# The opening of a two-layer decoder and its cosine stage: loads by another queue, a square root, and zero tiles on TensorE

## Chip, cores and metric

The kernel runs on one core of one Trainium2 chip. The metric is device time of one execution in microseconds (us): before the change 787.95 us, the median of three runs (786.38 to 789.19). The engines are named as in the profile: PE (TensorE matmul) and PEld (its weight loads), DVE (VectorE), ACT (ScalarE), POOL (GpSimd) and SP (SyncE, which issues DMAs); ACTq and SPq are the sequencers of ACT and SP at work on a DMA issue.

## What is computed

Sixteen sequences of 128 tokens with 128 features go through two pre-norm layers, all in f32. Each part adds to `x`:

```python
x = x + _L0_attn_ref(_layernorm(x), ...)            # causal self-attention, 16 heads of 8
x = x + _L0_xattn_ref(_layernorm(x), ctx_768, ...)  # cross-attention, 16 heads of 8
x = x + _L0_ffn_ref(_layernorm(x), ...)             # 8 experts, 2 per token
x = x + _L1_attn_ref(_layernorm(x), ...)            # attention over the batch, 16 heads of 64
x = x + _L1_xattn_ref(_layernorm(x), ctx_768, ...)  # cosine stage
x = x + _L1_ffn_ref(_layernorm(x), ...)             # quantised gated MLP
```

The layer norm is `(x - mean) / sqrt(var + 1e-5)` over the features. The part that the change touches late in the kernel is

```python
v = jnp.einsum('bsd,hd->bsh', visual_features, Wv) + bv
t = jnp.einsum('bsd,hd->bsh', text_features, Wt) + bt
dots = jnp.einsum('bih,bjh->bij', v, t)
denom = jnp.maximum(vn[:, :, None] * tn[:, None, :], EPS)   # vn, tn: norms of the rows of v and t
return dots / denom
```

## The kernel before

The program is a sequence of blocks with a barrier of all engines between them. In each block every engine has an instruction list written out by hand, and the engines wait on semaphores; nothing reorders a list. Two blocks matter here.

**`layer0_attentions`** holds the self-attention (tiles 0 to 15, one per sequence) and the cross-attention (tiles 16 to 31) in one software pipeline over steps t = -4 to 32. Ahead of the loop stands an opening. ACT issues DMAs for `ident` and `signs` (L616, L617) and then the seven loads of `AttentionWeights.load` (L149 to L158: two weight matrices of 256 KB, then `wv`, `upperf`, `sidef`, `wo`, `bo` of 64 KB each), waits for the first two and copies `ident` into `identb` (L621). SP meanwhile issues the four loads of `x`, four sequences each (L306). DVE takes mean and variance of the first four sequences (`input_statistics(0)`, L659 to L670), ACT forms the inverse root as Ln and then Exp with scale -0.5 (`roots(0, 0)`, L607 and L609), DVE makes one Newton step (`scales(0, 0)`, L677 to L681) and normalises tile 0 into `xn` (L696), and PE transposes it (L432). PE's first instruction waits for `xn`, for `ident` and `signs`, and for all seven weight loads; DVE's copies of the weights (L168) and POOL's addition of the bias (L363) wait for the seven loads too.

In steps -3 and -2 ACT also fills the two constant tiles `row[0]` and `row[1]`, 128 x 2048 each, with -BIG times the identity (`prepare_row`, L612; they lie in `over_xhi` and `over_xlo`), after it has copied PE's results out (L553) and made the four query copies (L567). The semaphore `prepared` counts five such constants: `identb`, `upper` (L636), `side` (L639) and the two rows. PE waits for three of them in step -2; SP waits for all five before it writes the first line of maxima into a row (L303).

**`cosine_block`** works on eight pairs of sequences, u = 0 to 7, in a pipeline of two to three steps. For pair u, DVE normalises two tiles (L1731), PE turns them (L1648, `turn`), ACT copies them to `xt` (L1700), PE projects them to 64 features (L1655, `project`), ACT squares them (L1688, `sq`) and adds the bias (L1690, `vt`), PE sums the squares into two columns of PSUM (L1661, `sums`) and takes the inner products (L1669, `products`), ACT takes the root (L1695), DVE floors and inverts it (L1737, L1740), POOL multiplies by the inverse norms of the text side (L1720), DVE multiplies with the products (L1745), adds to `x` (L1750) and takes statistics for the next norm (L1756, L1759). PE's list has in step u: turn(u+2), project(u+1), sums(u), products(u). DVE's has: normalise(u+3), the multiplication of pair u-1, floor and inverse of u, the addition and statistics of u-1. The sums of odd and even pairs go to PSUM banks 4 and 5; `sums(u)` waits until the root of pair u-2 has been taken.

Of the kernel before, what the change touches and what calls it, by code (L numbers as in the profile page):

```python
# [15 lines left out]
BF16 = mybir.dt.bfloat16  # L16
# [205 lines left out]
def layer0_attentions(nc, M, d):  # L222
# [11 lines left out]
    with ExitStack() as ctx:  # L234
# [45 lines left out]
        with nc.Block() as block:  # L280
# [3 lines left out]
            def _(sp):  # L284
# [20 lines left out]
                for q in range(4):  # L305
                    sp.dma_start(x[:, 4 * q:4 * q + 4, :],  # L306
                                 d["x"][4 * q:4 * q + 4].rearrange("b p d -> p b d")).then_inc(s[f"x{q}"], 16)
                sp.wait_ge(s["prepared"], 5)
                for t in range(FIRST, N):
                    if valid(t + 4, N) and cross(t + 4):  # L310
                        load_context(t + 4)
# [108 lines left out]
            def _(pe):  # L420
# [98 lines left out]
                for t in range(FIRST, N + 1):  # L519
                    if t == -3:  # L520
                        pe.wait_ge(s["masks"], 4)
                    if t == -2:
                        pe.wait_ge(s["prepared"], 3)
# [20 lines left out]
            def _(act):  # L544
# [57 lines left out]
                def roots(k, g):  # L602
# [5 lines left out]
                    wait(act, s[f"ln{k}"], g, plus=1)  # L608
# [9 lines left out]
                M.self_weights.load(act, d, s["weights"])  # L618
                act.wait_ge(s["consts"], 32)
                W = M.self_weights  # L620
                nc.scalar.activation(W.identb[:, :], ident[:, :], ACT.Copy).then_inc(s["prepared"], 1)  # L621
                roots(0, 0)
                for t in range(FIRST, N + 1):
# [24 lines left out]
                    if t in (-3, -2):  # L648
                        prepare_row(t + 3)

            @block.vector
            def _(dve):
# [19 lines left out]
                def scales(k, g):  # L672
# [5 lines left out]
                    wait(dve, s[f"square{k}"], g, plus=1)  # L678
                    nc.vector.tensor_tensor(slope[k][:, :], square[k][:, :], var[:, r], ALU.mult).then_inc(s[f"slope{k}"], 1)
                    wait(dve, s[f"slope{k}"], g, plus=1)  # L680
# [62 lines left out]
                scales(0, 0)  # L743
# [876 lines left out]
def cosine_block(nc, M, d):  # L1620
# [5 lines left out]
    with ExitStack() as ctx:  # L1626
# [3 lines left out]
            limited dot_ps cosine x_done stats aggr""")  # L1630
# [6 lines left out]
        turn_bank, vt_bank, sum_bank, dot_bank = M.bank[0:2], M.bank[2:4], M.bank[4:6], M.bank[6:8]  # L1637
        halves = lambda t: t[:, 0:2 * S].rearrange("p (j s) -> p j s", j=2)

        with nc.Block() as block:  # L1640

            @block.tensor
            def _(pe):
                def turn(u, p):
# [12 lines left out]
                def sums(u, p):  # L1657
                    wait(pe, s["sq"], u, plus=1)
                    wait(pe, s["norm"], u, plus=-1)
# [12 lines left out]
                for u in range(-2, N):  # L1672
                    if valid(u + 2, N):
                        turn(u + 2, u % 2)
                    if valid(u + 1, N):
                        project(u + 1, (u + 1) % 2)
                    if valid(u, N):
                        sums(u, u % 2)
                        products(u, u % 2)

            @block.scalar
            def _(act):
# [9 lines left out]
                def roots(u, p):  # L1692
                    wait(act, s["sum_ps"], u, plus=1)
                    wait(act, s["floored"], u, plus=-1)
                    nc.scalar.activation(norm[p][:, :], sum_bank[p][:, 0:2], ACT.Sqrt).then_inc(s["norm"], 1)  # L1695
# [28 lines left out]
            def _(dve):  # L1724
                scales_on_vector(nc, M, dve, s)
# [505 lines left out]
```

## Time and profile before

| | before |
|---|---|
| median of three runs | 787.95 us (786.38 to 789.19) |
| the profiled execution's own time | 788.09 us |
| span of its trace | 786.3 us |
| PE, PEld busy | 79%, 58% of the span |
| DVE, ACT, POOL busy | 59%, 47%, 34% |
| mean granted TensorE clock | 0.881 of full speed |

The trace covers one execution. Time in it counts from the start of its span. A granted clock of 1.00 is TensorE's level of 2.4 GHz and 0.50 is 1.2 GHz; a mean between the two in a stretch says that the clock changed in it. The busy shares are averages over six parts with different limits, so a change in one place is read from the rows of that place. Matmuls overlap in the pipeline: a row that merges n of them gives the time from the first start to the last end.

### The profile page before, as it was taken

Reading aid. Unit: us, or ns where it says so; the run is one execution under the profiler, and the core shown is the slowest. Engines: PE = TensorE matmul, PEld = TensorE weight load, DVE = VectorE, ACT = ScalarE, POOL = GpSimd, SP = SyncE. Lnnn points to the kernel's source line nnn. Section 1 sums busy time; section 2 is a strip of 40 time slices with the busy share of each in tenths; the row PEclk is TensorE's granted clock in tenths of the full one; section 3 lists DMA queues with packets and bytes.
Section 4 is the critical chain, followed back from the end, with each engine's and each line's share of the span. In section 5 each row is a group of like instructions: output and inputs, shape, how many; then the busy total and the mean of one; then the engine's idle time right before and its main releaser. Section 6 shows DMA issues by size and latency. Waiting matters only on the chain. (4 is left out here: it accounts for less than half of the span.)

```text
span 786.3 us, 16978 instructions
## 1 busy us (share of the span) xinstructions
PE 620.1 (79%) x6347; PEld 453.4 (58%) x6377; DVE 467.1 (59%) x1262; ACT 370.0 (47%) x801; POOL 265.1 (34%) x369
## 2 busy tenths in 40 slices
PE   3799999889999855268999932889999997595775
PEld 1455555555666534236998821666878786363454
DVE  2456565577887857832443427485757573555995
ACT  5576764867767532025444451525253533233342
POOL 3133223443444212750454461031313131144542
PEclk9899999999999995555999975899999999556899
DMA  3023253343122211124566530200000000000000
GB/s 100 2 60 84 66 128 101 91 101 83 39 57 64 67 34 52 52 78 150 194 215 207 198 90 18 85 2 1 3 1 3 1 3 2 1 0 0 1 27 28
DMA packets 53023, 48.95 MB, mean 62 GB/s; under 512 B 10219, under 2 KB 45533, under 8 KB 52685
## 3 DMA queue, kind: packets, MB, share of 16 engines
q1 hardware_dynamic: 46925, 41.09, 17.6%
q0 software_dynamic: 2496, 4.27, 1.7%
q10 hardware_dynamic: 3520, 2.50, 1.2%
q8 instruction: 51, 0.84, 0.4%
q14 instruction: 31, 0.25, 0.1%
HBM read 18.68 MB, written 15.54 MB: 44 GB/s over the span
## 5 line engine op out<-in xcount | busy, mean ns | idle before, releaser
L573 ACT ACTIVATE ptx<-bank 128x512 f32<-128x512 f32 x128 | 66.1, 603 | 88.9 <-PE bank L486 88.8
L1562 POOL COPY ptx<-over_pt 32x512 f32<-32x512 f32 x64 | 38.9, 608 | 138.6 <-DVE over_pt L1532 135.8
L1122 POOL DMA_INDIRECT results<-moe_y,moe_dest x46 | 45.2, 983 | 61.6 <-DVE moe_y L1259 54.6
L727 DVE SCALAR_TENSOR_TENSOR ptx<-ptx,bank 128x512 f32<-128x512 f32 x64 | 41.1, 683 | 26.2 <-PE bank L495 24.4
L386 POOL TENSOR_TENSOR x<-x,l_back 128x128 f32<-128x128 f32 x32 | 14.5, 454 | 124.3 <-ACT l_back L586 113.1
L482 PE MATMUL bank<-ke 32*128 32x512 f32 x256 | 37.4, 651 | 19.1 <-issue 15.5
L712 DVE TENSOR_REDUCE l_m<-bank 128x4 f32<-128x512 f32 x64 | 40.9, 678 | 18.2 <-PE bank L470 18.2
L1462 ACT ACTIVATE ke<-bank 64x512 f32<-64x512 f32 x64 | 37.9, 592 | 16.3 <-PE bank L1393 15.5
L1117 POOL DMA_INDIRECT slots<-xs,moe_pos x32 | 32.7, 1022 | 28.4 <-DVE moe_pos L1202 19.3
L712 DVE TENSOR_REDUCE l_m_raw<-bank 128x4 f32<-128x512 f32 x64 | 40.7, 673 | 0.1
L1436 PE MATMUL bank<-over_ot,over_wo 128*128 128x128 f32 x256 | 33.4, 284 | 6.1 <-DVE over_ot L1538 6.1
L368 POOL TENSOR_TENSOR ke<-ke,heads 128x512 f32<-128x512 f32 x32 | 33.3, 1040 | 11.8 <-ACT ke L553 9.2
L1505 DVE COPY over_q<-bank 128x512 f32<-128x512 f32 x32 | 22.1, 690 | 24.7 <-PE bank L1393 24.7
L686 DVE BATCH_NORM_STATS2 l_stats<-x 128x6 f32<-128x128 f32 x32 | 9.3, 290 | 46.1 <-POOL x L386 46.1
L513 PE MATMUL bank<-ptx,ke 128*32 128x128 f32 x1024 | 34.6, 276 | 2.3 <-DVE ptx L727 2.2
L1436 PEld LDWEIGHTS bank<-over_ot,over_wo 128*128 128x128 f32 x256 | 30.2, 194 | 8.0 <-DVE over_ot L1538 6.9
L513 PE MATMUL bank<-ptx,head_ones 128*32 128x128 f32 x1024 | 33.9, 273 | 0.0
L732 DVE RECIPROCAL l_rden<-bank 128x128 f32<-128x128 f32 x32 | 30.4, 949 | 3.5 <-PE bank L513 3.5
L1045 ACT ACTIVATE moe_h<-bank,ptx 128x256 f32<-128x256 f32 x48 | 19.7, 470 | 26.9 <-PE bank L967 26.9
L1426 PE MATMUL bank<-ptx,over_v 128*64 128x128 f32 x512 | 31.5, 276 | 0.0
L1426 PEld LDWEIGHTS bank<-ptx,over_v 128*64 128x64 f32 x512 | 27.6, 137 | 5.4 <-issue 4.8
L513 PEld LDWEIGHTS bank<-ptx,ke 128*32 128x32 f32 x1024 | 26.1, 109 | 7.1 <-issue 3.6
(344 smaller groups left out, 1641.9 us busy)
## 6 DMA issues: line engine op xcount, KB each, us to landing
slots<-blank SPq DMA_DIRECT2D x16, 528.0 KB, 4.7
ptx<-w SPq DMA_DIRECT2D x12, 578.0 KB
ke<-w SPq DMA_DIRECT2D x11, 578.0 KB, 3.3
w<-in_w SPq DMA_DIRECT2D x16, 256.0 KB
moe_xb<-slots SPq DMA_DIRECT2D x23, 132.0 KB
x<-in_x SPq DMA_DIRECT2D x4, 256.0 KB, 5.5
w<-results SPq DMA_DIRECT2D x4, 256.0 KB, 5.8
w<-results ACTq DMA_DIRECT2D x4, 256.0 KB, 5.6
```

The source lines that it names most:

```text
L368: nc.gpsimd.tensor_tensor(kxx[t % 2][:, :, :], front[(t - 3) % 4][:, 1, :].rearrange("p (a k) -> p a k", a=1).broadcast_to([128, 4, S]), M ...
L482: nc.tensor.matmul(score_bank[g][:, :], k[r, :], qxx[t % 4][r, :, :].rearrange("p j q -> p (j q)"), start=True, stop=False, skip_group_che ...
L513: mm = nc.tensor.matmul(pv_bank[32 * g:32 * g + 32, part * S:(part + 1) * S], w, probs[t % 2][:, g, j * S:(j + 1) * S], start=(j == 0), st ...
L573: nc.scalar.activation(probs[t % 2][:, g, :], score_bank[g][:, :], ACT.Exp, scale=SCALE0).then_inc(s["probs"], 1)
L712: nc.vector.tensor_reduce(mx[:, 4 * g:4 * g + 4], top_bank[g][:, :].rearrange("p (j k) -> p j k", j=4), AX.X, ALU.max, negate=True).then_i ...
L727: nc.vector.scalar_tensor_tensor(probs[t % 2][:, g, :], probs[t % 2][:, g, :], 1.0, floor_bank[g][:, :], ALU.min, ALU.max).then_inc(s["cli ...
L1117: nc.gpsimd.indirect_dma_start(M.slots, bass.IndirectOffsetOnAxis(pos[:, k, 4 * q + j:4 * q + j + 1], 0), M.xs[:, 4 * q + j, :], None).the ...
L1122: nc.gpsimd.indirect_dma_start(M.results, bass.IndirectOffsetOnAxis(dest[j % 4][:, n:n + 1], 0), y[j % 4][:, n, :], None, bounds_check=2 * ...
L1426: mm = nc.tensor.matmul(o_bank[r // 4][j:j + 64, r % 4 * S:(r % 4 + 1) * S], v[t % 3][:, h // 8, h % 8 * HB:(h % 8 + 1) * HB], ptx[t % 2][ ...
L1436: mm = nc.tensor.matmul(y_bank[:, 0:S], wo[:, r, :], ot[t % 2][:, r, :], start=r == 0, stop=r == PAIR - 1)
L1462: nc.scalar.activation(ke[h, r, j, :], ring[at_block(t, r, 1) % 3][h, :], ACT.Copy).then_inc(s["ke"], 1)
L1562: nc.gpsimd.tensor_copy(ptx[t % 2][r, :, r], pt[t % 2][r, :, :]).then_inc(s["spread"], 1)
```

## The change

Opening: SP issues the load of the first four sequences of `x`, then the seven weight loads, then the other three loads of `x`; ACT issues only `ident` and `signs`. ACT fills `row[0]` right after these two have landed, then takes Sqrt of the first four variances, and DVE takes the reciprocal in place of the Newton step; `identb` comes after the root. `row[1]` is filled at the end of step -1 in place of step -2. PE's wait in step -2 becomes four constants, SP's first wait four, with a wait for the fifth in step 0. Later groups of roots keep Ln, Exp and the Newton step.

Cosine stage: DVE clears a bf16 tile `filler`, 128 x 512, at the head of its list. PE multiplies that tile with itself into a bank of its own (bank 5) twice after each `turn` and twice after each `project`, in all ten steps u = -2 to 7: 40 matmuls whose results nobody reads. To free the bank, the sums of odd and even pairs share bank 4, and `sums(u)` now waits until the root of pair u-1 has been taken.

```diff
-                for q in range(4):
+                def load_input(q):
                     sp.dma_start(x[:, 4 * q:4 * q + 4, :],
                                  d["x"][4 * q:4 * q + 4].rearrange("b p d -> p b d")).then_inc(s[f"x{q}"], 16)
-                sp.wait_ge(s["prepared"], 5)
+
+                load_input(0)
+                M.self_weights.load(sp, d, s["weights"])
+                for q in range(1, 4):
+                    load_input(q)
+                sp.wait_ge(s["prepared"], 4)
                 for t in range(FIRST, N):
+                    if t == 0:
+                        sp.wait_ge(s["prepared"], 5)
...
                     if t == -2:
-                        pe.wait_ge(s["prepared"], 3)
+                        pe.wait_ge(s["prepared"], 4)
...
-                    wait(act, s[f"ln{k}"], g, plus=1)
+                    wait(act, s[f"ln{k}"], g, plus=k)
...
                 act.dma_start(M.signs[:, :], d["signs"]).then_inc(s["consts"], 16)
-                M.self_weights.load(act, d, s["weights"])
                 act.wait_ge(s["consts"], 32)
                 W = M.self_weights
+                prepare_row(0)
+                act.wait_ge(s["var0"], 1)
+                nc.scalar.activation(root[:, 0:4], var[:, 0:4], ACT.Sqrt).then_inc(s["root0"], 1)
                 nc.scalar.activation(W.identb[:, :], ident[:, :], ACT.Copy).then_inc(s["prepared"], 1)
-                roots(0, 0)
...
-                    if t in (-3, -2):
-                        prepare_row(t + 3)
+                    if t == -1:
+                        prepare_row(1)
...
                 input_statistics(0)
-                scales(0, 0)
+                dve.wait_ge(s["root0"], 1)
+                nc.vector.reciprocal(rstd[:, 0:4], root[:, 0:4]).then_inc(s["ready0"], 1)
...
-        turn_bank, vt_bank, sum_bank, dot_bank = M.bank[0:2], M.bank[2:4], M.bank[4:6], M.bank[6:8]
+        turn_bank, vt_bank, sum_bank, dot_bank, filler_bank = M.bank[0:2], M.bank[2:4], (M.bank[4][:, 0:2], M.bank[4][:, 2:4]), M.bank[6:8], M.bank[5]
+        filler = one("filler", [128, 512], BF16)
...
+                def keep_busy(n):
+                    pe.wait_ge(s["filler"], 1)
+                    for _ in range(n):
+                        nc.tensor.matmul(filler_bank[:, :], filler[:, 0:128], filler[:, :], start=True, stop=True)
...
                 def sums(u, p):
                     wait(pe, s["sq"], u, plus=1)
-                    wait(pe, s["norm"], u, plus=-1)
+                    wait(pe, s["norm"], u)
...
                 for u in range(-2, N):
                     if valid(u + 2, N):
                         turn(u + 2, u % 2)
+                    keep_busy(2)
                     if valid(u + 1, N):
                         project(u + 1, (u + 1) % 2)
+                    keep_busy(2)
                     if valid(u, N):
                         sums(u, u % 2)
                         products(u, u % 2)
...
+                nc.vector.memset(filler[:, :], 0.0).then_inc(s["filler"], 1)
                 scales_on_vector(nc, M, dve, s)
```

ACT's list at the opening of `layer0_attentions` before the change, from its second DMA to the first copy of a result of PE (`l_var`, `l_log` and `l_root` are variance, logarithm and root of the first four sequences):

```order
L617 DMA signs<-in_signs 128x2
L149 DMA self_wide_q<-in_self_wq 128x512
L150 DMA self_wide_k<-in_self_wk 128x512
L152 DMA self_wv<-in_self_wv 128x128
L154 DMA self_upperf<-in_causal_upper 128x128
L155 DMA self_sidef<-in_causal_side 128x128
L157 DMA self_wo<-in_self_wo 128x128
L158 DMA self_bo<-in_self_bo 128x128
L621 ACT_TABLE_LOAD
L621 ACTIVATE self_identb<-ident 128x128
L607 ACT_TABLE_LOAD
L607 ACTIVATE l_log<-l_var 128x4
```

Behind these stand a third table load and the Exp (L609). The same stretch of ACT's list after the change (`over_xhi` is the constant row 0):

```order
L624 DMA signs<-in_signs 128x2
L619 ACT_TABLE_LOAD
L619 ACTIVATE over_xhi<-ident 128x2048
L629 ACT_TABLE_LOAD
L629 ACTIVATE l_root<-l_var 128x4
L630 ACTIVATE self_identb<-ident 128x128
L560 ACTIVATE ke<-bank 128x128
```

Seven DMA issues, one table load and one activation have left ACT's list ahead of the root, and the 128 x 2048 fill has come in ahead of it. SP's list at the opening after the change, which before held the four loads of `x` in one row (x4):

```order
L306 DMA x<-in_x 128x4x128
L149 DMA self_wide_q<-in_self_wq 128x512
L150 DMA self_wide_k<-in_self_wk 128x512
L152 DMA self_wv<-in_self_wv 128x128
L154 DMA self_upperf<-in_causal_upper 128x128
L155 DMA self_sidef<-in_causal_side 128x128
L157 DMA self_wo<-in_self_wo 128x128
L158 DMA self_bo<-in_self_bo 128x128
L306 DMA x<-in_x 128x4x128 x3
```

The second to fourth loads of `x` now stand behind the seven weight loads. PE's list at the head of the cosine stage before the change, up to the first products:

```order
L1648 MATMUL bank<-ident,cos_xn 128x128 x4
L1655 MATMUL bank<-cos_xt,cos_wv 64x256
L1648 MATMUL bank<-ident,cos_xn 128x128 x2
L1655 MATMUL bank<-cos_xt,cos_wv 64x256
L1661 MATMUL bank<-ones,cos_sq 128x1 x2
L1669 MATMUL bank<-cos_tt,cos_vt 128x128 x2
```

And the same stretch after the change (`cos_filler` is the zero tile):

```order
L1665 MATMUL bank<-ident,cos_xn 128x128 x2
L1659 MATMUL bank<-cos_filler 128x512 x4
L1665 MATMUL bank<-ident,cos_xn 128x128 x2
L1659 MATMUL bank<-cos_filler 128x512 x2
L1672 MATMUL bank<-cos_xt,cos_wv 64x256
L1659 MATMUL bank<-cos_filler 128x512 x2
L1665 MATMUL bank<-ident,cos_xn 128x128 x2
L1659 MATMUL bank<-cos_filler 128x512 x2
L1672 MATMUL bank<-cos_xt,cos_wv 64x256
L1659 MATMUL bank<-cos_filler 128x512 x2
L1678 MATMUL bank<-ones,cos_sq 128x1 x2
L1686 MATMUL bank<-cos_tt,cos_vt 128x128 x2
```

Twelve zero matmuls now stand ahead of the first sums, and four in each step from there on.

## Rows read from the trace of the kernel before

**Rows 1.** The page's second part: granted TensorE clock in tenths, 40 slices of the span

```profile
PEclk9899999999999995555999975899999999556899
```

**Rows 2.** Timeline of the opening, all engines: start us, us, engine, line, operation, [idle before]

```profile
0.74 2.09 SPq L306 DMA_DIRECT2D x<-in_x  x4
...
5.03 0.24 POOL L345 TENSOR_SCALAR copies<-signs 128x2 f32<-128x2 f32 x1 [2.24 <-DMA signs<-in_signs]
...
5.38 0.45 ACTq L158 DMA_DIRECT2D self_bo<-in_self_bo  x1
5.51 0.17 DVE L670 TENSOR_SCALAR l_var<-l_mv 128x4 f32<-128x4 f32 x1
...
5.86 1.28 ACT L621 ACT_TABLE_LOAD   x1 [5.86 <-issue]
...
9.00 1.28 ACT L609 ACT_TABLE_LOAD   x1
10.30 0.20 ACT L609 ACTIVATE l_root<-l_log 128x4 f32<-128x4 f32 x1
...
11.12 0.35 DVE L696 TENSOR_SCALAR l_xn<-x,l_mv,l_rstd 128x128 f32<-128x128 f32 x1
...
11.62 0.44 PE L432 MATMUL bank<-ident,l_xn 128*128 128x128 f32 x1 [11.62 <-DVE l_xn L696]
...
12.36 0.87 DVE L659 BATCH_NORM_STATS2 l_stats<-x 128x6 f32<-128x128 f32 x4
...
15.74 1.90 ACT L612 ACTIVATE over_xhi<-ident 128x2048 fp32r<-128x2048 f32 x1
```

**Rows 3.** DMA issues of the first 14 us: queue, KB each, us from issue to landing

```profile
x<-in_x SPq DMA_DIRECT2D x4, 256.0 KB, 5.5
...
self_bo<-in_self_bo ACTq DMA_DIRECT2D x1, 64.0 KB, 5.3
```

**Rows 4.** Busy us (x instructions) by stretch: PE, PEld, DVE, ACT, POOL, granted clock, DMA

```profile
26.00:27.00 1.00, 1.00 (x9) 0.14 (x5) 0.00 (x0) 0.01 (x1) 0.00 (x0) 0.89 0.00 0
696.00:700.00 4.00, 4.00 (x14) 2.69 (x15) 1.90 (x9) 1.59 (x5) 1.52 (x2) 0.50 0.00 0
722.00:723.00 1.00, 1.00 (x4) 0.40 (x3) 0.00 (x0) 0.09 (x1) 0.00 (x0) 0.73 0.00 0
```

**Rows 5.** Timeline, PE's matmuls outside the cosine stage at either level of the clock

```profile
23.70 1.91 PE L462 MATMUL bank<-self_upper,self_identb 128*128 128x512 bf16 x4
...
34.23 0.81 PE L462 MATMUL bank<-self_upper,self_identb 128*128 128x512 bf16 x3
...
655.45 2.05 PE L1436 MATMUL bank<-over_ot,over_wo 128*128 128x128 f32 x16 [0.79 <-DVE over_ot L1538]
...
718.01 1.54 PE L1906 MATMUL bank<-gate_w,mlp_xt 128*128 128x352 f32 x2 [0.47 <-ACT mlp_xt L1953]
```

**Rows 6.** Timeline of the cosine stage, all engines: its head, one steady step, its tail

```profile
674.25 1.28 ACT L219 ACT_TABLE_LOAD   x1 [6.19 <-PEq L1571]
...
676.74 1.20 PE L1648 MATMUL bank<-ident,cos_xn 128*128 128x128 f32 x4 [8.16 <-DVE cos_xn L1731]
...
684.54 0.42 DVE L1745 TENSOR_TENSOR cos_cosine<-bank,cos_m 128x256 f32<-128x256 f32 x1 [1.12 <-POOL cos_m L1720]
...
684.92 1.01 PE L1661 MATMUL bank<-ones,cos_sq 64*128 64x1 f32 x4
...
685.79 1.20 PE L1669 MATMUL bank<-cos_tt,cos_vt 64*128 64x128 f32 x4
...
688.58 1.01 PE L1661 MATMUL bank<-ones,cos_sq 64*128 64x1 f32 x4
...
705.99 0.42 DVE L1745 TENSOR_TENSOR cos_cosine<-bank,cos_m 128x256 f32<-128x256 f32 x1 [0.68 <-POOL cos_m L1720]
...
706.78 1.61 POOL L1720 TENSOR_SCALAR cos_m<-cos_inv 128x128 f32<-128x128 f32 x2 [0.83 <-DVE cos_inv L1740]
...
708.42 0.42 DVE L1745 TENSOR_TENSOR cos_cosine<-bank,cos_m 128x256 f32<-128x256 f32 x1 [0.68 <-POOL cos_m L1720]
```

More of the change, by code:

```diff
@@ L677, in scales @@
                     nc.vector.scalar_tensor_tensor(square[k][:, :], root[:, r], -0.5, root[:, r], ALU.mult, ALU.mult).then_inc(s[f"square{k}"], 1)
-                    wait(dve, s[f"square{k}"], g, plus=1)
+                    wait(dve, s[f"square{k}"], g, plus=k)
                     nc.vector.tensor_tensor(slope[k][:, :], square[k][:, :], var[:, r], ALU.mult).then_inc(s[f"slope{k}"], 1)
-                    wait(dve, s[f"slope{k}"], g, plus=1)
+                    wait(dve, s[f"slope{k}"], g, plus=k)
                     nc.vector.scalar_tensor_tensor(rstd[:, r], slope[k][:, :], 1.5, root[:, r], ALU.add, ALU.mult).then_inc(s[f"ready{k}"], 1)
@@ L1629, in cosine_block @@
         s = semaphores(nc, "cos", """variance root rstd xn xt_ps xt vt_ps vt sq sum_ps norm floored inverse
-            limited dot_ps cosine x_done stats aggr""")
+            limited dot_ps cosine x_done stats aggr filler""")
         N = B // 2
@@ L1694, in roots @@
                     wait(act, s["floored"], u, plus=-1)
-                    nc.scalar.activation(norm[p][:, :], sum_bank[p][:, 0:2], ACT.Sqrt).then_inc(s["norm"], 1)
+                    nc.scalar.activation(norm[p][:, :], sum_bank[p], ACT.Sqrt).then_inc(s["norm"], 1)
                 def turned(u, p):
```

## The prediction

> **What bounds the kernel now.** I read the page's clock line first [rows 1]: most slices are at 9 or 8 tenths, but a few stand at 5, among them the two around 690 us, the cosine stage. Then the timelines of the two places that the change touches, since the busy shares of the whole span say nothing of either.
>
> Opening [rows 2]: PE does nothing until 11.62, when it gets the first normalised tile. What ends last there is ACT. The variance is there at 5.51 + 0.17 = 5.68, but ACT issues DMAs until 5.38 + 0.45 = 5.83, loads three tables one after another (the first at 5.86, the third at 9.00) and has the root at 10.30 + 0.20; DVE's three short steps lead to `xn` at 11.12 and PE starts 0.50 later. The other thing PE waits for, the last weight load, is issued at 5.38 and takes 5.3 [rows 3], so it lands at 10.7: only 0.4 ahead of `xn`.
>
> Cosine stage [rows 4, 6]: between 696 and 700 PE is busy for 4.00 of 4.00 us at a granted clock of 0.50, the 1.2 GHz level, while DVE, ACT and POOL are at half or less. The sums come every 688.58 - 684.92 = 3.66 us; PE's own list is the period. Where PE has run out of turns and projections, the last two multiplications stand 708.42 - 705.99 = 2.43 apart: that is the loop of DVE and POOL, 1.61 of it POOL's two multiplications and the rest DVE's floor, inverse and product. So at a faster PE the next bound is about 2.43; with the normalisations of the steady part on DVE beside it I take 2.5.
>
> **The opening, part by part.** ACT's two remaining issues end at about 1.8, and the first table load waits for nothing, so it lies in ACT's idle time. `signs` lands by 5.03 [rows 2]; `row[0]` then takes 1.90, to 6.93; the Sqrt table 1.28, to 8.21; the root 0.20; a reciprocal on 128 x 4, for which the nearest row is the small DVE operation of 0.17; with hand-overs of some 0.03 `xn` starts at 8.7 and PE at 9.2, against 11.62: 2.4 us earlier. `row[0]` now stands on this path, but what it replaces there is longer (two table loads, `identb` and seven issues).
>
> The condition is the weights. SP needs 2.09 for four issues, 0.52 each; the eighth in its list, `bo`, is issued at 0.74 + 7 x 0.52 = 4.4. With the 5.3 of its row it lands at 9.7; but behind fewer bytes (three quarters of `x` now come after it), so I expect 8 to 9.7. If 9.7, PE starts at about 9.8 and the gain is 1.8; if it landed at 10.7 as now, 0.8. I take 2.2, near the chain's 2.4. The three loads of `x` that are moved behind seven issues start at 4.9; with the 5.5 of their row the second lands at 10.4, where DVE would want it at 12.36 - 2.4 = 10.0 [rows 2]. DVE's statistics there are followed by a wait for PE's values, which hides the 0.4; without that cover it would cost the 0.4. POOL's list is not moved, and its wait for the weights ends no later than PE's.
>
> The two fills of 1.90 leave steps -3 and -2. ACT's copy behind each was held up by it, but PE was streaming its mask and score matmuls meanwhile, and DVE's maxima wait for these; I cost both removals at nothing, with the length of one, 1.9, as the upper bound. In step -1 the second fill stands where ACT has nothing to do but wait for the first scores, so it is hidden there. SP's new wait in step 0 is met by then, and PE's for four constants too, since the fourth is now the first that is made.
>
> By the rows, a load is followed by the next activation at once: 9.00 + 1.28 = 10.28, activation at 10.30 [rows 2]. The Trainium skill, "ScalarE: Activation LUTs", section "What ACT_TABLE_LOAD costs", puts a drain of about 1.38 us beside each load of 1.28, some 2.66 for every switch of sets. As an estimate by that page the new root would come 1.4 later, the opening would give about 1.0 and the kernel would take 783.1; the trace agrees on the load and shows no drain, so this has no part in the sum.
>
> **The zero tiles.** Each is a bf16 matmul of 128 x 512, the form of L462 [rows 5]: four take 1.91 at the lower level, one every 0.43; at the upper three take 0.81, and with 0.38 as the length of one in the pipeline they come every 0.216. Four per step cost 0.86 at 2.4 GHz and 1.72 at 1.2 GHz. They buy time only if the clock rises. L462 itself, followed by score matmuls, is what PE did before the rise in the stretch at 26 us, and the MLP's 352-column matmuls from 718.01 on ended in a rise inside 722 to 723 [rows 4, 5]; the cosine stage's own short matmuls never had one. So I expect a rise some 4.5 us after PE's start at 676.74, at about 681, as in the MLP.
>
> A step at the upper level: the f32 work of 3.66 falls at least to half, 1.83; by the products, four in 1.20 at the lower level (0.30 each), against 16 in 2.05 (0.128 each) for the same 128 columns at the upper [rows 5, 6], a ratio of 2.3, it falls to 1.57. With 0.86 the step of PE is 2.43 to 2.7, just about DVE's and POOL's 2.5. I take 2.55.
>
> There are eight multiplications L1745, at 684.54 for the first and 708.42 for the last [rows 6]: seven intervals, 23.9 us. At 2.55 they take 17.9, a gain of 6.0. Against it stands the head. Twelve zero tiles now come before the first sums. Until 681 PE does two turns, six tiles and a projection; then six tiles (1.3), a turn and a projection (0.8) at the upper level, so the first sums come at about 683.5, where they now come 3.66 before 684.92, at 681.26. This is 2.2 later; ACT and DVE take up some 0.2 of it. The stage ends 6.0 - 2.0 = 4.0 earlier.
>
> The rest costs nothing: the clearing of the tile on DVE lies under ACT's table load of 1.28 at 674.25 [rows 6], which DVE's next step waits for anyway (a clear is a few tenths at most). `sums(u)` now waits for the root of u-1, which ACT takes right after the sums of u-1, a whole step earlier. After the stage PE idles while DVE and POOL start the MLP, so I expect the clock there as now. What is late next: DVE and POOL.
>
> **Sum.** 788.09 - 2.2 - 4.0 = 781.9 against the profiled execution's own time, 786.3 of it span. That execution lies 0.14 above the median, so 781.8 as a median. Bounds: the opening gives 0.8 to 4.3 (chain plus one fill); the cosine stage from about 1 (a step of 2.7 and a late rise, which puts the head at +4) to 6.5 (2.5 and an early one). That is 777.3 to 786.3; most of it lies in 779 to 784.5.
>
> **The rivals.** (a) PE stays the bound at the upper level: changes between tiles and f32 work cost something, and the f32 passes keep more of their fixed part. With 0.6 of 3.66 and 0.86 the step is 3.0, the gain 23.9 - 21.0 - 2.0 = 0.9, the time 785.0. For it: f32 weight loads are not hidden behind matmuls in this stage (2.69 busy beside PE's 4.00). Against it: the 0.128 of L1436.
>
> (b) The clock does not rise: the zero tiles are pure load. Twelve at 0.43 less 0.8 of idle time before the first sums, 4.4; then five steps of 3.66 + 1.72 = 5.38 and two shorter of 4.7 and 3.7, 35.3 against 23.9. Together 15.8 lost: 788.09 - 2.2 + 15.8 = 801.7, slower than before. It decides at the level of the clock between 681 and 700. For it: the stage shows PE busy throughout at 0.50. Against it: L462 is the same form, and it did see a rise. This is also the case in which the change does not do what it is written for.
>
> (c) The clock rises and falls again within the stage, because a faster PE waits in every step for DVE and POOL. With half the steps at 5.38 and half at 2.55 the seven intervals take 27.8, the head 2.0 more: 788.09 - 2.2 + 5.9 = 791.8. For it: in the MLP the clock rose at 722, and yet its first two slices stand at 6 and 8, so it fell again [rows 1, 4]. Against it: in the stage before, PE waits for DVE between its bursts, as with the 0.79 ahead of 655.45 [rows 5], and that slice stays at 9 [rows 1]. The Trainium skill, "TensorE: Matmul & The Clock Gate", section "A second HAM failure mode: psum-queue depth-cycling", tells of a kernel whose short pauses between groups of matmuls let the gate swing between its levels; the trace has such swings in the MLP.
>
> (d) The removed fills give their bound in the opening, 4.3, and DVE's loop runs at 2.43, which makes the cosine stage's gain 6.9 - 1.0: 788.09 - 4.3 - 5.9 = 777.9.
>
> **How the numbers follow.** Forecast with its bounds 0.66, (a) 0.13, (b) 0.07, (c) 0.07, (d) 0.07. A measurement of this kernel can tell about 0.3%, 2.4 us, from no change: faster means under 785.6. Faster: forecast 0.65, (a) 0.08, (d) 0.07, in sum 0.80. Same: forecast 0.01, (a) 0.05, (c) 0.01, in sum 0.07. Slower: (b) 0.07, (c) 0.06, in sum 0.13. The range 778.5 to 786.0 takes in the forecast's bounds and most of (a), and leaves out (b), (c) and half of (d).
>
> **What would show it.** Right: PE's first matmul at 9.0 to 9.8; a granted clock of 1.00 from about 681 less 2 through the cosine stage; L1745's successors 2.5 to 2.7 apart, their DVE waiting for POOL rather than for ACT's root. Wrong: a last weight landing after 10; a clock of 0.50 at a step of 5.4 (b), or changing (c); PE without idle time at a step of 3 (a); or the first steps of the layer giving back what the opening gained.

## The result and the profile after

The changed kernel takes 785.06 us as the median of seven runs (781.63 to 786.43), the kernel before in the same comparison 789.19 (786.38 to 790.1, seven runs): a ratio of 0.9958 with an interval of 0.9938 to 0.9978. The profiled execution took 785.83, 784.0 of it span, against 788.09 and 786.3. So the kernel is faster by about 0.4%, where 0.8% was forecast; the time lies inside the range. It also lies almost on the 785.0 of rival (a), which is in part luck, as the sum below shows.

The clock line of the page, which answers to [rows 1]: the two slices of the cosine stage stand at 6 and 9 where both stood at 5.

```profile
PEclk9799999999999985566999975899999999696898
```

The opening, which answers to [rows 2], in the timeline of all engines (start us, us, engine, line, operation):

```profile
4.14 0.43 SPq L158 DMA_DIRECT2D self_bo<-in_self_bo  x1
...
5.19 1.91 ACT L619 ACTIVATE over_xhi<-ident 128x2048 fp32r<-128x2048 f32 x1 [2.12 <-DMA signs<-in_signs]
...
7.12 1.28 ACT L629 ACT_TABLE_LOAD   x1
8.42 0.20 ACT L629 ACTIVATE l_root<-l_var 128x4 f32<-128x4 f32 x1
...
8.65 0.18 DVE L752 RECIPROCAL l_rstd<-l_root 128x4 f32<-128x4 f32 x1 [2.94 <-ACT l_root L629]
8.87 0.35 DVE L704 TENSOR_SCALAR l_xn<-x,l_mv,l_rstd 128x128 f32<-128x128 f32 x1
9.13 0.22 DVE L168 COPY self_wq<-self_wide_q 128x128 f32<-128x128 f32 x1
...
9.36 0.45 PE L439 MATMUL bank<-ident,l_xn 128*128 128x128 f32 x1 [9.36 <-DVE l_xn L704]
```

This is the chain that the prediction wrote down: fill, Sqrt table, root, reciprocal, first normalised row. PE starts at 9.36 instead of 11.62. The copies of the weights (L168) follow the row without a gap, so the weights are there by 9.13; in the DMA issues of this trace `bo` lands 4.2 after its issue at 4.14, at about 8.3.

One steady step of the cosine stage, PE's and two of DVE's lines of the same view, which answers to [rows 6]:

```profile
689.98 0.60 PE L1678 MATMUL bank<-ones,cos_sq 64*128 64x1 f32 x4
690.01 0.42 DVE L1765 TENSOR_TENSOR cos_cosine<-bank,cos_m 128x256 f32<-128x256 f32 x1 [0.27 <-POOL cos_m L1739]
690.45 0.69 PE L1686 MATMUL bank<-cos_tt,cos_vt 64*128 64x128 f32 x4
...
690.82 0.17 DVE L1757 TENSOR_SCALAR cos_floored<-cos_norm 128x2 f32<-128x2 f32 x1 [0.38 <-ACT cos_norm L1714]
...
691.07 0.44 PE L1665 MATMUL bank<-ident,cos_xn 128*128 128x128 f32 x2
...
691.34 0.59 PE L1659 MATMUL bank<-cos_filler 128*128 128x512 bf16 x2
...
691.87 0.65 PE L1672 MATMUL bank<-cos_xt,cos_wv 128*64 128x256 f32 x2
...
692.44 0.60 PE L1659 MATMUL bank<-cos_filler 128*128 128x512 bf16 x2
...
692.98 0.27 PE L1678 MATMUL bank<-ones,cos_sq 64*128 64x1 f32 x1
```

From start to start: sums 0.47, products 0.62, turn 0.27, two tiles 0.53, projection 0.57, two tiles 0.54: 3.00, and no PE line has an idle time in brackets. DVE waits in every step, for ACT's root (0.38) and for POOL (0.27). PE's list is still the period, at the upper level.

The stretches of the stage and of the MLP's head (busy us and instructions of PE, PEld, DVE, ACT, POOL; granted clock; DMA), which answer to [rows 4]:

```profile
673.50:683.87 10.37, 9.50 (x37) 4.42 (x38) 3.21 (x12) 3.09 (x9) 1.44 (x2) 0.77 0.01 2
683.87:701.67 17.80, 17.48 (x97) 10.09 (x98) 12.18 (x55) 7.26 (x24) 9.37 (x12) 1.00 0.00 0
707.15:719.30 12.15, 7.51 (x19) 4.21 (x17) 4.88 (x13) 4.72 (x10) 7.53 (x10) 0.50 0.01 2
```

The head of the stage takes 10.37 from the first normalised row to the first product on DVE, against 8.46 before. The eight products then stand between 683.87 and 704.11, 20.2 instead of 23.9 in [rows 6]: a gain of 3.6 and a loss of 1.9, so 1.7 net. In the MLP the clock is at 0.50 for the first 12.15 us, where before it was for 11.03.

### The profile page after: what moved, and what is told of

Same layout as the page of the kernel before. It is cut to its first block and busy times, and to the rows that moved or that the text cites. A ratio compares the mean times of both kernels' runs of the same rounds, so it can differ in the third digit from the quotient of the medians.

```text
span 784.0 us, 17054 instructions
## 1 busy us (share of the span) xinstructions
PE 616.0 (79%) x6384; PEld 449.4 (57%) x6417; DVE 467.0 (60%) x1261; ACT 369.5 (47%) x799; POOL 265.1 (34%) x369
```

## The experiments

Of the kernels below, the first four (the parts alone, and fewer tiles) share the runs of the kernel before (median 788.05, 23 runs). Four others (the three of the MLP, and the root first) share another set (789.55, 11 runs). The last four were run once each, beside one run of 786.12; the 23 runs of the kernel before spread from 783.07 to 792.35, so of these four the traces are read and not the times. "Lead" is how much earlier than in the profile before the same instruction starts.

**The two parts alone.** First the opening without the zero tiles, then the zero tiles without the opening (the diff's edits up to the reciprocal, or those of the cosine stage).

> The opening alone: the loads by SP, the square root and the moved constant rows; the cosine stage is that of before. Theory: PE's first matmul comes at 9.36 as in the changed kernel, 2.26 us ahead of before, and nothing between there and the cosine stage takes it back on average, so the median falls by about 2.2 us, to a ratio of 0.997. Rival: the lead is given back within the first steps of the layer, as the profiled execution of the changed kernel shows for 0.9 of it (lead 2.26 at PE's start, 1.37 at the second tile's scores); then the gain is 1.0 to 1.4, a ratio of 0.9985.

> The zero tiles and the shared bank of the sums alone; the opening is that of before. Theory: PE remains the bound of the stage at the upper clock with a step of 3.00, the head costs 1.9, and the stage ends 1.7 us earlier than before; the median falls by 1.7, a ratio of 0.998. Rival: the MLP behind it starts in another state of the clock and takes the gain back, as the profiled execution of the changed kernel suggests (4.3 ahead at the end of the stage, 3.7 at the first down projection, 2.3 at the end); then the ratio is 1.000.

The opening alone: 785.09 (781.27 to 788.42), ratio 0.9959 [0.9936, 0.9982]. PE starts at 9.30, the layer's fifth group of exponentials (`ptx`, 61.41 against 63.94) has a lead of 2.53, and the cosine stage is as before. The interval leaves out the 0.9985 of a lead that is given back. The zero tiles alone: 787.08 (783.85 to 791.07), ratio 1.000 [0.9974, 1.0027], although their stage got shorter by 1.57. This interval holds both the theory's 0.998 and the rival's 1.000, so the time alone does not decide between them; that some 1.0 of the 1.57 is lost again is read from the MLP's profiles, below. The joined change gains no more than the opening alone (0.9958 against 0.9959).

PE's lines of a step in the kernel with the opening alone, at the lower level:

```profile
678.93 1.11 PE L1664 MATMUL bank<-cos_xt,cos_wv 128*64 128x256 f32 x2
679.97 1.01 PE L1670 MATMUL bank<-ones,cos_sq 64*128 64x1 f32 x4
680.85 1.20 PE L1678 MATMUL bank<-cos_tt,cos_vt 64*128 64x128 f32 x4
681.98 0.69 PE L1657 MATMUL bank<-ident,cos_xn 128*128 128x128 f32 x2
682.59 1.12 PE L1664 MATMUL bank<-cos_xt,cos_wv 128*64 128x256 f32 x2
```

Start to start they are 1.04 (projection), 0.88 (sums), 1.13 (products) and 0.61 (turn): 3.66. The same four in the changed kernel, where a tile follows the turn and the projection, are 0.57, 0.47, 0.62 and 0.27: 1.93, or 0.53 of the time, not 0.43 or 0.50.

**Fewer tiles.** One tile instead of two at each place, and tiles in the first two steps alone:

```diff
-                    keep_busy(2)
+                    keep_busy(1)
                     if valid(u + 1, N):
                         project(u + 1, (u + 1) % 2)
-                    keep_busy(2)
+                    keep_busy(1)
```

```diff
-                    keep_busy(2)
+                    if u < 0:
+                        keep_busy(2)
```

(the second edit at both places).

> The changed kernel with one zero matmul in each place instead of two, 20 instead of 40. Theory (PE is the bound at a step of 3.00): the step falls by two tiles of 0.216 to 2.57, close to the 2.44 to 2.5 of the loop of DVE and POOL, and the head shortens by 1 to 1.5; the stage gets some 4 us shorter than with two, 0.995 of the changed kernel, provided that the clock still rises. Rival 1 (the step is set by something other than PE's list): the step stays at 3.0. Rival 2: with half the tiles the clock does not rise or does not stay, and the step is 3.66 + 0.86 = 4.5, some 8 us longer than the changed kernel.

> The changed kernel with the zero matmuls only in the two steps ahead of the first sums (8 of 40), none in the steady steps. Theory (the clock needs the tiles to rise, and what PE does then decides whether it stays): either the clock rises and stays, and the step is that of DVE and POOL, 2.44 to 2.5, the stage 4 us shorter than in the changed kernel; or it falls back once the tiles are gone, and the later steps are 3.66 as before, the stage some 3 us longer than in the changed kernel. The second is taken as likelier, since the stage without tiles never rose.

One tile: 779.35 (777.79 to 782.11), ratio 0.9895 [0.9861, 0.993]. A step, PE:

```profile
686.76 0.60 PE L1678 MATMUL bank<-ones,cos_sq 64*128 64x1 f32 x4
687.23 0.69 PE L1686 MATMUL bank<-cos_tt,cos_vt 64*128 64x128 f32 x4
687.85 0.44 PE L1665 MATMUL bank<-ident,cos_xn 128*128 128x128 f32 x2
688.12 0.38 PE L1659 MATMUL bank<-cos_filler 128*128 128x512 bf16 x1
688.43 0.65 PE L1672 MATMUL bank<-cos_xt,cos_wv 128*64 128x256 f32 x2
689.01 0.39 PE L1659 MATMUL bank<-cos_filler 128*128 128x512 bf16 x1
689.33 0.60 PE L1678 MATMUL bank<-ones,cos_sq 64*128 64x1 f32 x4
```

The clock stays at 1.00, the step is 2.57, and the f32 work in it comes to 1.94 by the same count. A place with one tile takes 0.31 to 0.32, a place with two 0.53 to 0.54.

Tiles in the head alone: 780.48 (779.68 to 782.68), ratio 0.9913 [0.9881, 0.9946]. Its stretches, and two successive products on DVE:

```profile
677.00:687.00 10.00, 9.03 (x52) 5.77 (x52) 5.25 (x24) 5.71 (x19) 4.59 (x6) 0.99 0.01 2
688.00:700.00 12.00, 10.54 (x39) 7.91 (x38) 8.25 (x39) 3.74 (x12) 7.04 (x10) 0.50 0.00 0
```

```profile
684.57 0.42 DVE L1767 TENSOR_TENSOR cos_cosine<-bank,cos_m 128x256 f32<-128x256 f32 x1 [0.28 <-POOL cos_m L1741]
...
687.09 0.42 DVE L1767 TENSOR_TENSOR cos_cosine<-bank,cos_m 128x256 f32<-128x256 f32 x1 [0.28 <-POOL cos_m L1741]
```

Without tiles in a steady step, the level still up, the products stand 2.52 apart, and PE waits for DVE: this is the loop of DVE and POOL that the prediction put at 2.5. But PE now pauses in each step, the level falls behind 687, and it stays at 0.50 to the end of the stage; it doesn't swing. The fall was expected as the likelier case, the price was not: from the first normalised row to the last product the stage takes 28.74, where it takes 30.61 with two tiles throughout and 32.34 before.

One step of this kernel, ahead of these, shows what the f32 work takes at the upper level with no tiles in it and no idle time on PE:

```profile
681.47 0.69 PE L1686 MATMUL bank<-cos_tt,cos_vt 64*128 64x128 f32 x4
682.08 0.44 PE L1665 MATMUL bank<-ident,cos_xn 128*128 128x128 f32 x2
682.45 0.65 PE L1672 MATMUL bank<-cos_xt,cos_wv 128*64 128x256 f32 x2
683.03 0.60 PE L1678 MATMUL bank<-ones,cos_sq 64*128 64x1 f32 x4
683.50 0.69 PE L1686 MATMUL bank<-cos_tt,cos_vt 64*128 64x128 f32 x4
```

Products 0.61, turn 0.37, projection 0.58, sums 0.47: 2.03, or 0.55 of 3.66. The turn takes 0.37 ahead of the projection and 0.27 ahead of a tile; the other three are as in the changed kernel.

**What a tile costs.** Two kernels, run once each: tiles of 256 columns in the same number and places, and the four tiles of 512 at one place.

```diff
-                        nc.tensor.matmul(filler_bank[:, :], filler[:, 0:128], filler[:, :], start=True, stop=True)
+                        nc.tensor.matmul(filler_bank[:, 0:256], filler[:, 0:128], filler[:, 0:256], start=True, stop=True)
```

```diff
-                    keep_busy(2)
+                    keep_busy(4)
                     if valid(u + 1, N):
                         project(u + 1, (u + 1) % 2)
-                    keep_busy(2)
```

> The changed kernel with zero tiles of 256 columns instead of 512, in the same number and places. In the changed kernel a steady step of the cosine stage was 3.00 us, of which two tiles at one place took 0.53 to 0.54 from start to start; with one tile at each place a place took 0.31 to 0.32 and the step 2.57. Theory (a second tile costs its columns, 0.22, and each place some 0.10 for the change between f32 and bf16): a place takes 0.31 to 0.33 and the step 2.55 to 2.60, if the level stays at 1.00. Rival (a tile costs 0.27 whatever its columns): 3.0. Rival (half the columns are too few): the level falls back to 0.50 in the stage and the steps are 3 to 4 us.

> The changed kernel with the four zero tiles of a step of the cosine stage at one place, behind the turned rows, instead of two there and two behind the projection. Theory (0.22 for a tile and some 0.10 for each place): one place of 0.95 to 1.00 in the place of two of 0.53, and a step of 2.88 to 2.95 instead of 3.00. Rival (each tile costs 0.27): 3.00. If the place matters in another way (the projection waits longer for its turn, or PE pauses somewhere), PE shows idle time and the step is over 3.00.

Half the columns: 778.57. Its lines around the place behind the projection:

```profile
688.78 0.39 PE L1659 MATMUL bank<-cos_filler 128*128 128x256 bf16 x2
689.11 0.60 PE L1678 MATMUL bank<-ones,cos_sq 64*128 64x1 f32 x4
```

All four tiles at one place: 781.89.

```profile
690.38 1.03 PE L1659 MATMUL bank<-cos_filler 128*128 128x512 bf16 x4
691.34 0.65 PE L1672 MATMUL bank<-cos_xt,cos_wv 128*64 128x256 f32 x2
691.92 0.60 PE L1678 MATMUL bank<-ones,cos_sq 64*128 64x1 f32 x4
```

Two half tiles take 0.32 to 0.33 and the step is 2.58 (686.53 to 689.11, sums to sums); four whole ones take 0.96 and the step is 2.90 (689.02 to 691.92). A flat 0.27 for each tile would have left the step at 3.00 in both. From start to start each place holds 0.215 for a tile of 512 columns and some 0.10 beside it. But 0.10 of this is no addition at the place behind the turned rows, where the turn in front gets shorter by as much. Against the 2.03 without tiles:

| tiles in a step, at the upper level | step | over 2.03 | of it columns, 0.215 for 512 | rest |
|---|---|---|---|---|
| none (tiles in the head alone) | 2.03 | | | |
| four, all behind the turned rows | 2.90 | 0.87 | 0.86 | 0.01 |
| one behind the turned rows, one behind the projection | 2.57 | 0.54 | 0.43 | 0.11 |
| two halves at each of the two places | 2.58 | 0.55 | 0.43 | 0.12 |
| two at each of the two places (the changed kernel) | 3.00 | 0.97 | 0.86 | 0.11 |

So what tiles add to a step is their columns and some 0.11 wherever a place behind the projection is among them. No kernel had tiles behind the projection alone, so this part is a difference between rows; whether it is a weight load that isn't hidden or a change between the two kinds of work wasn't tried.

**What the MLP takes back.** The kernel with one tile once more, then with tiles in PE's idle time from the last products to the MLP's first gate matmul, then with four more ahead of the stage's first transposes:

```diff
+                keep_busy(4)
                 for u in range(-2, N):
...
                         products(u, u % 2)
+                keep_busy(12)
...
                 pe.wait_ge(s["clear"], 2)
+                keep_busy(10)
                 pe.wait_ge(s["weights"], 3)
...
                 def step(u, p):
+                    if u == -1:
+                        keep_busy(2)
```

(the first line in the third kernel only; the tile's memory is shared by both stages).

> The changed kernel with one zero tile instead of two at each of the two places of a step of the cosine stage, a second measurement beside the runs that stand next to it. Both theories expect what its first run gave: steps of 2.57 us in the cosine stage, about 779 to 780 us; it is here so that the versions below have it on the same chip.

> The kernel with one zero tile at each place, and zero tiles too where PE idles between the cosine stage and the first gate and up matmuls of the MLP: 12 behind the last products of the cosine stage, 10 behind the transposes of the MLP's weights, 2 behind the first turned rows. In the run with one tile the MLP's first eight gate and up matmuls took 709.33 to 714.39, 5.06 us at a granted clock of 0.50, and the two groups behind them at 1.00 took 0.38 to 0.46 a matmul. Theory (what the MLP gives back is its head at the lower level, because PE idles ahead of it): the clock stands at 1.00 when the first gate matmul starts, the eight take 2.5 to 3.2 us, from the MLP's first row to its first hidden transpose copy 24 to 25 us instead of 26.2, and the whole is 1 to 2 us under the kernel with one tile. Rival (the head is bound by DVE, POOL and ACT's table load, 709.60 to 710.88, not by PE): within 0.5 us of it. Rival (the tiles are in the way: ten at the lower level are 4.3 us where 4.3 are free): up to 1 us over it.

> As the kernel with tiles in the MLP's head too, and four zero tiles more at the start of the cosine stage, ahead of its first transposes, where PE waited from 671.4 to 673.5 for ACT's table load and root. In the run with one tile the clock rose at 677.4, 3.9 us after PE's first instruction of the stage, and the first cosine product came 9.07 us after the first normalised row, against 8.46 in the kernel before. Theory (the head of the cosine stage is lost because the tiles run at the lower level until the clock rises): the clock rises about 2 us earlier, the first cosine product comes 8.0 to 8.5 us after the first row, and the whole is 0.5 to 1 us under the kernel without these four tiles. Rival (the head hangs on the chain through ACT and DVE, and the level matters little): within 0.3 us of it.

One tile: 778.03 (776.71 to 782.16), ratio 0.9863 [0.9835, 0.989]. With tiles ahead of the MLP: 777.11 (774.93 to 777.64), 0.9847 [0.9823, 0.9871]. With the four early ones too: 777.7 (774.95 to 780.38), 0.9857 [0.9833, 0.9881]. The MLP's first matmuls in the kernel with one tile, and in the one with tiles ahead of them:

```profile
709.23 1.54 PE L1926 MATMUL bank<-gate_w,mlp_xt 128*128 128x352 f32 x2 [0.47 <-ACT mlp_xt L1973]
...
714.09 0.63 PE L1919 MATMUL bank<-ident,mlp_xq 128*128 128x128 f32 x2
```

```profile
705.99 1.38 PE L1927 MATMUL bank<-gate_w,mlp_xt 128*128 128x352 f32 x2
...
709.10 0.38 PE L1920 MATMUL bank<-ident,mlp_xq 128*128 128x128 f32 x2
```

The eight gate and up matmuls with the turn behind them start within 4.86 in the one and 3.11 in the other, and from the MLP's first row to its first hidden transpose copy it is 23.30 instead of 26.10. The first pair still ran at the lower level (1.38 for two), so the theory's first point, a clock at 1.00 from the first gate matmul, was missed; the eight took what was expected, and the head gained more than expected (24 to 25). So the head hangs on PE's level, not on DVE, POOL or the table load, and the tiles were not in the way. From the MLP's first row to the end the profile gives 73.86 against 75.49. The medians differ by 0.9 and the two intervals overlap, so a gain over the kernel with one tile is shown in the stage and not in the total.

The early tiles gained nothing. The stretch ahead of the rise in the kernel without them and in the one with them:

```profile
669.30:673.40 4.10, 3.36 (x9) 1.46 (x9) 2.37 (x9) 0.38 (x1) 0.00 (x0) 0.51 0.00 0
```

```profile
667.80:673.40 5.60, 5.41 (x14) 2.05 (x15) 2.58 (x10) 1.52 (x4) 0.00 (x0) 0.50 0.01 1
```

From 673.4 to the first product both are at 1.00. PE was busy from 667.84 on, some 2 us earlier than without these tiles (670.04), and the clock rose at the same 673.4; the first product came 9.06 after the first row, as without them (9.07). So neither the theory nor its rival was put to the test: what an earlier rise would be worth is left open, since this run didn't bring one.

**The opening, edit by edit.** The square root alone (with DVE's reciprocal, as in the change), the loads alone, and the opening with the root ahead of the row's fill:

```diff
+                act.wait_ge(s["var0"], 1)
+                nc.scalar.activation(root[:, 0:4], var[:, 0:4], ACT.Sqrt).then_inc(s["root0"], 1)
                 nc.scalar.activation(W.identb[:, :], ident[:, :], ACT.Copy).then_inc(s["prepared"], 1)
-                roots(0, 0)
```

```diff
-                M.self_weights.load(act, d, s["weights"])
...
+                load_input(0)
+                M.self_weights.load(sp, d, s["weights"])
```

```diff
-                prepare_row(0)
                 act.wait_ge(s["var0"], 1)
...
                 nc.scalar.activation(W.identb[:, :], ident[:, :], ACT.Copy).then_inc(s["prepared"], 1)
+                prepare_row(0)
```

> The kernel before with the first root by square root and reciprocal alone: the weights are loaded by ACT behind the constants, and the constant rows are filled in their old place. In the kernel before ACT's first table load stood at 5.86, right behind its last load, and the first normalised row at 11.12. Theory (the root chain sets the first row, the loads the weights): the table load of the square root at 5.9, the root at 7.2, the first normalised row near 7.6 and PE's first matmul near 8.1, but the last weight, issued at 5.38, lands near 10.7, so the first matmul on the weights comes at 11.2 to 11.7 instead of 12.52; a lead of 0.8 to 1.3 us where the whole opening has 2.3 to 2.5. Rival (the loads cost nothing): a first matmul on the weights near 9 and a lead of over 3 us.

> The kernel before with the weights loaded by the sync engine behind the first input, all else as it was: roots by Ln and Exp, constant rows in their old place. Theory (ACT's seven loads held its first table load back): the load of the Copy table comes at 1.8, under the wait for the constants, the Ln and Exp loads follow from 5.5, the first normalised row near 9.0 instead of 11.12, PE's first matmul at 9.4 to 9.8: a lead of 1.8 to 2.2 us, nearly that of the whole opening, since the square root then saves only one load and the row's fill eats it. Rival (the root's two loads are what counts): a lead under 1 us.

> The opening alone (no zero tiles), with ACT's first root ahead of the fill of the first constant row instead of behind it. In the run of the opening alone the fill stood at 5.13 for 1.91, the root's table load at 7.07, the root at 8.36, PE's first matmul at 9.30, and the copies of the weights at 9.08, right behind the first normalised row. Theory (the fill and the load behind it set the start; the last weight lands near 9): the root at 5.7, the first normalised row near 6.1, PE's first matmul at 6.5 to 6.7, but the copies of the weights wait for the last load until 8.8 to 9.5, so that the first matmul on the weights comes at 9.6 to 10.3 instead of 10.21, and the whole is 0 to 0.6 us under the opening alone. Rival (the weights land well before 9): the whole pipeline starts 2 us earlier and the time falls by as much. Rival (the fill, now behind the root, delays ACT's first copies): no gain or a loss of up to 1 us.

Square root alone (786.57): the first row is ready at 7.59, but nothing can use it.

```profile
7.59 0.35 DVE L697 TENSOR_SCALAR l_xn<-x,l_mv,l_rstd 128x128 f32<-128x128 f32 x1
10.72 0.23 DVE L168 COPY self_wq<-self_wide_q 128x128 f32<-128x128 f32 x1 [2.78 <-DMA self_bo<-in_self_bo]
...
10.79 0.45 PE L432 MATMUL bank<-ident,l_xn 128*128 128x128 f32 x1 [10.79 <-DMA self_bo<-in_self_bo]
```

DVE and PE both wait for the last weight, as the prediction's condition said they might. PE's first matmul comes at 10.79, not at 8.1: it too waits for the weights, which the expectation had overlooked. On the first matmul with the weights the lead is 0.83 (11.69, before 12.52).

Loads alone (784.73): PE's first matmul at 9.74, the first on the weights at 10.65, a lead of 1.87; both roots' tables are still loaded, at 5.62 and 7.13. So the loads are the larger part, and the square root adds 0.44 to it (10.21 in the opening alone) although the fill of 1.91 now stands ahead of the root.

Root first: 783.54 (780.84 to 784.75), ratio 0.992 [0.9896, 0.9945]. PE's first matmul at 8.66, but:

```profile
8.03 1.90 ACT L619 ACTIVATE over_xhi<-ident 128x2048 fp32r<-128x2048 f32 x1
...
9.83 0.25 ACT L560 ACTIVATE ke<-bank 128x128 f32<-128x128 f32 x1
...
10.23 0.77 PE L435 MATMUL bank<-ke,self_wq 128*128 128x128 f32 x2 [1.12 <-ACT ke L560]
```

The fill now holds back ACT's copy of the first transposed row, and the matmul on the weights starts at 10.23 against 10.21. At the fifth group of exponentials the lead is 2.00, no more than the opening's. The ratio is better than that of the opening alone, but the two intervals overlap ([0.9896, 0.9945] and [0.9936, 0.9982]), so a gain over it is not shown. Here `x` landed later than in the other run (statistics at 4.98 against 4.31), so the root at 7.72 is not the 5.7 expected; ACT's load of the table, too, waited for the variance.

## Why the prediction missed half of the gain

**The opening: right.** 2.2 was taken, 2.26 measured at PE's start; 1.91, 1.28, 0.20, 0.18 in that order. The condition held: the last weight is issued at 4.14 and the copies run at 9.13. The drain that the Trainium skill ("ScalarE: Activation LUTs", "What ACT_TABLE_LOAD costs") puts beside a load would have left about 1.0; the trace has the root 0.02 behind its load (7.12 + 1.28, then 8.42), and here the measurement decides. By the fifth group of exponentials the lead is between 1.39 (the changed kernel) and 2.53 (the opening alone) in the nine profiles of this opening, 1.94 on the mean; that spread is not explained here.

**The clock: right.** It rose at 678.3, 4.15 after PE's first matmul of the stage at 674.15; the forecast had 681 after a start at 676.74, less some 2 for the opening. It stood at 1.00 from 683.87 through 701.67. Rivals (b) and (c) fall for this kernel. What (c) feared, PE pausing for DVE and the level falling within the stage, is seen where the tiles stand in the head alone. The pauses that the Trainium skill warns of ("TensorE: Matmul & The Clock Gate", "A second HAM failure mode: psum-queue depth-cycling") brought no swing here: the run with tiles in the head alone fell once.

**The step: wrong.** The failed step is the term "With 0.86 the step of PE is 2.43 to 2.7, just about DVE's and POOL's 2.5. I take 2.55." It is 3.00, outside its own bounds, and PE's list is still the period. Both terms were too small. The f32 work takes 2.03 at the upper level, where 1.57 to 1.83 was taken: it does not fall to half but to 0.55 (products 1.13 to 0.61, projection 1.04 to 0.58, sums 0.88 to 0.47, turn 0.61 to 0.37). The products come every 0.155 there, not every 0.128 as L1436 [rows 5] does; that row is of sixteen equal matmuls in a row and of another shape, and which of the two makes the difference isn't shown. The tiles add 0.97, where 0.86 was taken from tiles in a row. Over the upper bound of 2.7 that is 0.20 for the f32 work and 0.11 for the tiles. Seven intervals gain 3.6 instead of 6.0. This is the mechanism of rival (a), in both its parts; rival (d) falls with the step too. The bound behind PE was right: 2.52 in the run with tiles in the head alone.

**The head: right in size.** A loss of 2.0 was taken, 1.9 measured. With one tile at each place it is 0.6 (9.07 against 8.46).

**What comes after the stage: wrong.** "After the stage PE idles while DVE and POOL start the MLP, so I expect the clock there as now." It idles, but the level comes back later:

| profile | level at PE's last products of the stage | MLP's first row to the clock's rise | to the first hidden transpose copy |
|---|---|---|---|
| before, opening alone, square root, loads, root first | 0.50 throughout | 9.96 to 11.03 | 24.72 to 25.55, mean 25.16 |
| tiles in the head alone | 0.50 from 687.5 | 11.18 | 25.65 |
| changed, tiles alone, one tile (twice), half, together | 1.00 | 12.01 to 12.34 | 26.10 to 26.24, mean 26.17 |
| tiles up to the MLP (twice) | 1.00 | up in the head | 23.30 and 23.48 |

Where the level was up there and PE then idled, the MLP's head took 1.0 longer on the mean than after a stage at 0.50 throughout, and longer in each of the six profiles than in any of the five; that the head hangs on the level is shown by the tiles up to the MLP, which take the loss away and more. Why the rise comes later after a stage at 1.00 is not shown: PE's first gate matmul comes 6.54 after the MLP's first row in the profile before and 6.56 after it in the changed kernel's. The MLP's last stretch, behind its eighth hidden transpose copy, takes 5.4 in the profile before, 6.7 in the changed kernel's, and 6.7 and 5.4 in the two of the kernel with one tile. So a single profile can differ by 1.3 there, and that is not put down to the change.

The sum by what was measured: 2.26 + 3.6 - 1.9 - 1.0 = 3.0, against 6.2 forecast, and against 789.19 x 0.0042 = 3.3 [1.7, 4.9] measured; with the mean lead of 1.94 it is 2.6. With the tiles alone it is 1.57 - 1.0 = 0.6, which lies inside their interval around 1.000. That the time came out on rival (a) is luck in its amounts: (a) had a step of 3.0 and a gain of 0.9 in the stage with nothing lost behind it, while the stage gave 1.7 and the MLP took 1.0 of it.

The sum does not hold as well for the kernel with one tile: 1.94 + 5.5 - 1.0 = 6.4, where the medians differ by 8.7 in its first set of runs and by 11.5 in its second. The first interval (5.5 to 11.0) holds it and the second (8.7 to 13.0) doesn't; what brings the rest is open.

## What to carry to other kernels

Zero tiles that raise the clock are work on the engine that they are to speed up: price the f32 groups from rows of groups as short as they are, and the tiles from the places where they will stand, and use the fewest that hold the level (one at a place instead of two was worth 5.5 us net in the stage instead of 1.7). A level raised in one stage shows in the head of the next, so look there too, and fill the pause between them. In an opening the loads and the chain that uses them each set a bound: at the first matmul on the weights the loads alone brought 1.87, the root alone 0.83, as it then waits for the last load, and both 2.31.

## What the runs showed that I had not expected

- What a bf16 tile adds to a step depends on its place: behind the turned rows its columns alone (four add 0.87), and some 0.11 more where there are tiles behind the projection too, for one, two and two half tiles alike.
- The short f32 groups of this stage fall to 0.55 of their time between the two levels (3.66 to 2.03), not to half.
- The clock's rise did not move when PE got work 2 us earlier: 673.4 with and without the four early tiles, in one profile each.
- PE's level at the end of one stage shows in the next: 26.17 against 25.16 for the MLP's head on the mean of six and of five profiles, with the same instructions there.
